# Softmax weights and residual tiles transposed by DMA, with scores in three PSUM banks

## The diff under test

In chunks 2 to 4, the normalised softmax weights of a unit (`e_sb`, 128 x 1024 bf16) are transposed by one DMA on SyncE's queue into `at_sb`, and AV waits for that DMA; the residual tile is transposed by another DMA on the same queue. Chunk 1 keeps TensorE's transposes, with `at_sb` laid out anew. Bank 7, free in those chunks, joins banks 5 and 6, so that the scores of successive units use (5, 6), (5, 7) and (6, 7). In those chunks the projection's bias is no longer added by a DMA that accumulates; it is loaded once to `brep_sb`, and VectorE adds it. For its room, the tanh buffers `tb` go from three to two. The normalisation is put within its slot and no longer a beat later. The core of the diff:

```diff
@@ -28,7 +28,7 @@
 NWGU = 4
 NRB = 4
 NX2 = 6
-NTB = 3
+NTB = 2
 NE = 3
 NAT = 3
 NSUB = 6
...
@@ -113,22 +113,19 @@
         def slot(self):
             k, u = self.k, self.u0 + self.k
             self.k += 1
-            if 0 <= k - 2 < NU:
+            if self.c == 0 and 0 <= k - 2 < NU:
                 put("AT", u - 2)
+            lo, hi = ((5, 6), (5, 7), (6, 7))[u % 3] if self.c > 0 else (5, 6)
             if k < NU:
-                put("S", u, 5)
+                put("S", u, lo, hi)
             if k >= 4 and k % 2 == 0:
                 put("AV", u - 4)
             if k < NU:
-                put("softmax", u, 5)
+                put("softmax", u, lo, hi)
             if 0 <= k - 1 < NU:
-                self.due = u - 1
-
-        def settle(self):
-
-            if self.due is not None:
-                put("norm", self.due)
-                self.due = None
+                put("norm", u - 1)
+                if self.c > 0:
+                    put("ATD", u - 1)
 
     def gu(c, m):
 
...
@@ -200,10 +197,13 @@
         yield
         put("ln1", c, t, pb)
         later(OUT, lambda: put("out1", c, t))
-        later(TR, lambda: between.append(("x2T", c, t, next_bank() if c == 0 else 7)))
+        if c == 0:
+            later(TR, lambda: between.append(("x2T", c, t, next_bank())))
+        else:
+            later(TR, lambda: put("x2D", c, t))
         if c > 0 and t < 2:
-            later(2, lambda: put("x0", c, t + 2))
-            later(7, lambda: put("bias", c, t + 2))
+            later(5, lambda: put("x0", c, t + 2))
+            later(14, lambda: put("bias", c, t + 2))
 
     att = Attn(0)
     due = 2
...
@@ -524,7 +531,11 @@
                 elif kind == "AV":
                     u = step[1]
                     claim(("AV", u), 4)
-                    t.wait_ge(free[7], got(("AT", u + 1), 7))
+                    if u < NU:
+                        t.wait_ge(free[7], got(("AT", u + 1), 7))
+                    else:
+                        for uu in (u, u + 1):
+                            t.wait_ge(d_at[uu % NAT], at_loads(uu))
                     if u % NU in (0, NPAIR):
                         t.wait_ge(free[7], got(("VT", unit(u)[1] // 2), 7))
                     for half, uu in enumerate((u, u + 1)):
...
@@ -571,9 +582,11 @@
                     _, c, m, b = step
                     gm = c * HC + m
                     a = 0 if kind == "G" else 1
-                    if m == 0 and a == 0:
+                    if m == 0 and a == 0 and c == 0:
                         xb = qbank["x2T", c, NTC - 1]
                         t.wait_ge(free[xb], got(("x2T", c, NTC - 1), xb))
+                    elif m == 0 and a == 0:
+                        t.wait_ge(d_x2, 16 * c * NTC)
                     if a == 0:
                         t.wait_ge(d_wgu[gm % NWGU], 16 * (gm // NWGU + 1))
                     x = xbuf((c + 1) % 2)
...
@@ -661,16 +674,25 @@
                     v.tensor_scalar_mul(QO_sb[:, j, c * CT:(c + 1) * CT],
                                         bank(b)[:, 0:CT], QSCALE).then_inc(free[b], 1)
                 elif kind == "softmax":
-                    _, u, b = step
-                    v.wait_ge(full[b + 1], got(("S", u), b + 1))
-                    v.tensor_reduce(
-                        nm_sb[:, u % 4, :],
-                        bank2(b).rearrange("p a (t u) -> p (a t) u", t=2),
-                        AX.X, ALU.max, negate=True).then_inc(s_max, 1)
+                    _, u, lo, hi = step
+                    v.wait_ge(full[lo], got(("S", u), lo))
+                    v.wait_ge(full[hi], got(("S", u), hi))
+                    if hi == lo + 1:
+                        v.tensor_reduce(
+                            nm_sb[:, u % 4, :],
+                            bank2(lo).rearrange("p a (t u) -> p (a t) u", t=2),
+                            AX.X, ALU.max, negate=True).then_inc(s_max, 1)
+                    else:
+                        v.tensor_reduce(
+                            nm_sb[:, u % 4, 2:4], bank(hi).rearrange("p (t u) -> p t u", t=2),
+                            AX.X, ALU.max, negate=True)
+                        v.tensor_reduce(
+                            nm_sb[:, u % 4, 0:2], bank(lo).rearrange("p (t u) -> p t u", t=2),
+                            AX.X, ALU.max, negate=True).then_inc(s_max, 1)
                 elif kind == "norm":
                     u = step[1]
-                    b = sbank[u] + 1
-                    v.wait_ge(free[b], got(("S", u), b))
+                    for b in sbank[u]:
+                        v.wait_ge(free[b], got(("S", u), b))
                     v.reciprocal(rr_sb[:, u % 4, :],
                                  sums_sb[:, u % 4, :]).then_inc(s_recip, 1)
                     v.wait_ge(s_recip, u + 1)
...
@@ -683,14 +705,24 @@
                     u = step[1]
                     v.wait_ge(full[7], got(("AT", u), 7))
                     v.tensor_copy(
-                        at_sb[:, u % NAT, :, :],
-                        bankB(7)[:, 0:1024].rearrange("p (x w) -> p x w", x=4)
+                        at_sb[:, u % NAT, :, :, :, :].rearrange("p h a b w -> p (h a b w)"),
+                        bankB(7)[:, 0:1024]
                     ).then_inc(free[7], 1)
                 elif kind == "ln1":
                     _, c, ti, b = step
-                    v.wait_ge(d_bias[proj_rb(c, ti)], 16 * x0_n[c, ti])
+                    if c == 0:
+                        v.wait_ge(d_bias[proj_rb(c, ti)], 16)
+                    else:
+                        v.wait_ge(s_bias, NTC * (c - 1) + ti + 1)
                     ln_head("LN1", c, ti, b, ("proj", c, ti), proj_rb(c, ti),
                             rb_sb[:, proj_rb(c, ti), :], 1.0)
+                elif kind == "bias" and step[1] > 0:
+                    _, c, ti = step
+                    if (c, ti) == (1, 0):
+                        v.wait_ge(d_brep, 16)
+                    r = rb_sb[:, proj_rb(c, ti), :]
+                    v.wait_ge(d_x0[proj_rb(c, ti)], 16 * x0_n[c, ti])
+                    v.tensor_tensor(r, r, brep_sb[:, :], ALU.add).then_inc(s_bias, 1)
                 elif kind == "out1":
                     _, c, ti = step
                     ln_tail("LN1", c, ti, proj_rb(c, ti), x2s_sb[:, x2_slot(c, ti), :])
...
@@ -790,15 +822,20 @@
                     s.activation(QO_sb[:, j, c * CT:(c + 1) * CT], bank(b)[:, 0:CT],
                                  AF.Copy, scale=QSCALE).then_inc(free[b], 1)
                 elif kind == "softmax":
-                    _, u, b = step
+                    _, u, lo, hi = step
                     s.wait_ge(s_max, u + 1)
-                    for x, (h, wt) in enumerate(HW):
-                        ex = s.activation(
-                            e_sb[:, u % NE, x, :], bank(b + h)[:, wt * 256:(wt + 1) * 256],
-                            AF.Exp, bias=nm_sb[:, u % 4, x:x + 1],
-                            accum_out=sums_sb[:, u % 4, x:x + 1])
-                        if wt == 1:
-                            ex.then_inc(free[b + h], 1)
+                    if u - NE >= NU:
+                        s.wait_ge(d_at[(u - NE) % NAT], at_loads(u - NE))
+
+                    for h, b in ((1, hi), (0, lo)) if (lo, hi) == (5, 7) else ((0, lo), (1, hi)):
+                        for wt in range(2):
+                            x = 2 * h + wt
+                            ex = s.activation(
+                                e_sb[:, u % NE, x, :], bank(b)[:, wt * 256:(wt + 1) * 256],
+                                AF.Exp, bias=nm_sb[:, u % 4, x:x + 1],
+                                accum_out=sums_sb[:, u % 4, x:x + 1])
+                            if wt == 1:
+                                ex.then_inc(free[b], 1)
                 elif kind == "AV":
                     u = step[1]
                     j, w = unit(u)
...
@@ -815,6 +852,9 @@
                     _, c, m, b = step
                     gm = c * HC + m
                     s.wait_ge(full[b], got(("GU", c, m), b))
+                    if gm >= NTB:
+                        old = ("GU", (gm - NTB) // HC, (gm - NTB) % HC)
+                        s.wait_ge(free[pair[old] + 1], got(old, pair[old] + 1))
                     s.activation(tb_sb[:, gm % NTB, :], bank(b)[:, 0:CT], AF.Tanh,
                                  scale=0.5 * FS).then_inc(s_tanh, 1)
                 elif kind == "lasth":
...
@@ -892,12 +932,14 @@
                         g.wait_ge(full[b], got(("Q", 3, 7), b))
                     g.dma_start(wd_sb[:, 8 * h:8 * h + 8, :],
                                 wd_d[:, 8 * h:8 * h + 8, :]).then_inc(d_wd[h], 16)
-                elif kind == "bias":
+                elif kind == "bias" and step[1] == 0:
                     _, c, ti = step
                     rb = proj_rb(c, ti)
                     g.wait_ge(d_x0[rb], 16 * x0_n[c, ti])
                     g.dma_start(rb_sb[:, rb, :], brep_d[:, :],
```

(57 more changed lines are left out.)

## What the kernel has to compute

```python
def attn(x):                       # x: 16384 x 1024
    q, (k, v) = x @ q_w.T, split(x @ kv_w.T)       # 16 heads of 64; one k, one v
    a = softmax(q_window @ k_window.T * 64**-0.5)  # windows of 256 tokens
    return concat_heads(a @ v_window) @ proj_w.T + proj_b
def ffn(x):                        # weights int8 / 127, hidden width 3072
    return (silu(x @ wg.T) * (x @ wu.T)) @ wd.T
x = layernorm(x + attn(x))
x = layernorm(x + ffn(x))
```

## The kernel as it stood

| | before |
|---|---|
| median of 3 runs | 735.24 us |
| profiled execution | 734.82 us, span of its slowest core 733.2 us |
| TensorE busy | 709.6 us (97%) |
| VectorE busy | 398.4 us (54%) |
| ScalarE busy | 252.0 us (34%) |
| GpSimd busy | 101.8 us (14%) |
| granted TensorE clock | 0.997 to 0.999 of full speed over the eight cores |
| moved by DMA | 91.21 MB, mean 124 GB/s |

### Its profile

How to read it: one execution, slowest core, us unless ns; L and a number is a source line. 1 busy time by engine, 2 the same in 40 slices (tenths; PEclk the granted TensorE clock), 3 DMA queues, 4 the chain that set the end, 5 groups by cost and what they waited for, 6 DMA issues and landing times.

```text
span 733.2 us, 12074 instructions; the slowest of 8 cores (731.6 to 733.2 us)
## 1 busy us (share of the span) xinstructions
PE 709.6 (97%) x4094; PEld 338.9 (46%) x4094; DVE 398.4 (54%) x817; ACT 252.0 (34%) x735; POOL 101.8 (14%) x204
## 2 busy tenths in 40 slices
PE   6999989999999999999999999999999999999996
PEld 3444434444444444444444444444444444444442
DVE  0677754777775234777684325877672324434223
ACT  1455643454443122545451213454441212111012
POOL 6002001112011011112111101111110102111000
PEclk9999999999999999999999999999999999999999
DMA  8999903335355004547155015346243105444011
GB/s 119 168 188 290 315 30 144 125 129 159 105 145 145 29 30 144 173 143 174 59 144 144 30 57 194 132 128 180 89 139 90 59 29 201 144 146 141 1 58 57
DMA packets 23674, 91.21 MB, mean 124 GB/s; under 512 B 2624, under 2 KB 2624, under 8 KB 22592
## 3 DMA queue, kind: packets, MB, share of 16 engines
q0 software_dynamic: 18864, 73.67, 36.7%
q1 hardware_dynamic: 4608, 16.52, 6.3%
q10 hardware_dynamic: 144, 0.26, 0.1%
HBM read 62.39 MB, written 8.39 MB: 97 GB/s over the span
## 4 chain that ended last, share of the span: by engine, by line
PE 86%; DVE 5%; DMA 3%; issue 3%; ACT 1%; POOL 1%; DVEq 0%; ACTq 0%; POOLq 0%
PE ps L427 46%; PE ps L600 21%; PE ps L551 8%; PE ps L519 4%; DMA xb<-xfc 3%; PE ps L503 2%; PE ps L534 2%; DVE nm L666 2%; PE ps L611 1%; PE ps L564 1%; DVE rb L628 1%; DVE eb L678 1%; ACT eb L796 1%; POOL hbuf L858 1%; PE ps L461 0%
## 5 line engine op out<-in xcount | busy, mean ns | idle before, releaser
L427 PE MATMUL ps<-xb,wgu_sb 128*128 128x512 bf16 x1536 | 341.0, 379 | 0.1
L427 PEld LDWEIGHTS ps<-xb,wgu_sb 128*128 128x128 bf16 x1536 | 146.0, 98 | 180.1 <-issue 11.0
L796 ACT ACTIVATE eb<-ps,nm 128x256 bf16<-128x256 f32 x256 | 118.0, 473 | 138.6 <-DVE nm L666 138.6
L600 PE MATMUL ps<-wdres,hbuf 128*128 128x512 bf16 x720 | 159.0, 379 | 0.0
L709 DVE SCALAR_TENSOR_TENSOR tb<-tb,ps 128x512 f32<-128x512 f32 x96 | 65.8, 685 | 87.6 <-ACT tb L818 87.5
L600 PEld LDWEIGHTS ps<-wdres,hbuf 128*128 128x128 bf16 x720 | 69.7, 98 | 82.0 <-issue 0.6
L777 ACT ACTIVATE x2s<-rb,ln 128x1024 bf16<-128x1024 f32 x31 | 35.6, 1149 | 161.3 <-DVE ln L633 161.3
L818 ACT ACTIVATE tb<-ps 128x512 f32<-128x512 f32 x96 | 57.2, 600 | 98.3 <-PE ps L427 97.8
L885 POOL DMA_DIRECT2D wgu_sb<-wgu x96 | 53.2, 559 | 238.6 <-PE ps L427 234.9
L714 DVE SCALAR_TENSOR_TENSOR hbuf<-tb,ps 128x512 bf16<-128x512 f32 x96 | 66.0, 688 | 25.4 <-PE ps L427 20.1
L666 DVE TENSOR_REDUCE nm<-ps 128x4 f32<-128x1024 f32 x64 | 77.8, 1215 | 2.8 <-PE ps L503 2.7
(11 more groups left out here) (79 smaller groups left out, 359.6 us busy)
## 6 DMA issues: line engine op xcount, KB each, us to landing
wgu_sb<-wgu POOLq DMA_DIRECT2D x96, 512.0 KB, 3.5
rb<-xtm SPq DMA_DIRECT2D x16, 512.0 KB, 7.0
rb<-brep POOLq DMA_DIRECT2D x16, 512.0 KB, 6.6
y<-rb SPq DMA_DIRECT2D x15, 512.0 KB, 2.6
wdres<-wd POOLq DMA_DIRECT2D x3, 2048.0 KB, 16.6
hbuf<-wq POOLq DMA_DIRECT2D x8, 256.0 KB, 15.5
wpsb<-wp POOLq DMA_DIRECT2D x2, 1024.0 KB, 41.1
xb<-xfc POOLq DMA_DIRECT2D x2, 512.0 KB, 9.3
```

The costliest lines, as they stand in the source:

```text
L427: last = t.matmul(out, lhs, rhs, start=i == 0, stop=i == len(pieces) - 1, tile_position=tpos)
L600: mm = t.matmul(bank(b + n)[:, 0:512], H_v[:, k, ti * 128:(ti + 1) * 128], wd_sb[:, k, n * 512:(n + 1) * 512], start=k == 0, stop=k == HC - 1)
L796: ex = s.activation(e_sb[:, u % NE, x, :], bank(b + h)[:, wt * 256:(wt + 1) * 256], AF.Exp, bias=nm_sb[:, u % 4, x:x + 1], accum_out=sums_ ...
```

## Measured

The kernel now needs 3.8% less time.

The kernel takes 707.33 us (median of 4 runs, 706.58 to 708.53) against 735.01 us (734.73 to 736.94) for the kernel before: 27.7 us faster, a ratio of 0.962 with a 95% interval of 0.9598 to 0.9641.

The account below looks back on a forecast made before the run. The prediction took the kernel as bound by TensorE, busy for 97% of the span. It took 22 + 5 = 27 us off 735 and charged 2 us for latency: 710 us, range 702 to 735.

Parts of the forecast that it names:

- softmax transposes: TensorE in chunks 2 to 4: removing 384 of 512 of these transposes, 8 in each of 48 slots, saves 22 us.
- residual tiles: TensorE: removing 96 of 128 residual transposes saves 5 us.
- the chain's shares: Chain of waits: softmax 3.5% and residual 1.0% of 733 us; three quarters of that are 19 and 5.5 us.
- the busy time: TensorE's busy spans: 39.0 and 9.8 us, three quarters of which are 29 and 7, but overlapping their neighbours.
- The new latency: Transposing DMA, wanted some 8 to 10 us after issue: should fit, with occasional waits behind residual loads; charged 2 us.
- the way to 770 us by a slow DMA: SyncE's queue: transposes of 10 to 12 us each stall AV matmuls and exponentials, about 770 us; chance of slower 0.19.
- the third score bank: Score banks: the third bank relieves waits that hardly exist; given no term in the sum.
- the bias adds: VectorE: gains twelve bias adds, but it is not the limit, so nothing in time.
- the 48 copies on VectorE that disappear: VectorE: loses 48 evictions, but it is not the limit, so that gives nothing.

## Review

### Why the prediction was right

**The main cause.** The change is faster because TensorE, busy for 97% of the span before and after, no longer does 480 transposes. Each group of eight held 0.45 us of TensorE's time in the chain of waits, end to end with the other matmuls; 60 groups make 27.0 us, and 27.7 were measured (735.01 to 707.33 us). What shows it outright is a kernel in which the softmax weights go by DMA and the scores use two banks, but TensorE does as many transposes of a constant that nobody reads: 728.5 us. The same kernel without these idle transposes took 711.0, so TensorE's time alone is worth 17.5 us there. What is missing from 48 x 0.45 = 21.6 shows up as shorter waits: with the idle transposes in place, TensorE's waits for a score bank fell from 5.2 to 2.4 us on the slowest core, and those for a transposing DMA from 1.8 to nothing. With the softmax weights truly back on TensorE the kernel took 731.0 us.

**The sum.** The prediction took 22 us for the softmax transposes and 5 for the residual tiles, weighing the chain's shares (19 and 5.5 us) against the busy time (29 and 7). The chain's pieces, 0.45 us a group, make 48 x 0.45 = 21.6 and 12 x 0.45 = 5.4. Busy time was too high because it counts spans that overlap those of the neighbours: a transpose is shown with 219 ns and a group of eight with 0.61 us, while the group holds 0.45 us of the chain, 56 ns for each. "TensorE: Matmul & The Clock Gate" of the Trainium skill, in "Part 4: PE-mode transpose", has about 275 ns for one in a kernel. The trace here has 219 ns for the span of one, and 56 ns as the price of one in a row of eight. The pitch of the attention slots, one behind every 24 gate and up matmuls, fell from 6.06 and 6.62 us to 5.61 and 6.17, which is the 0.45 itself. With the residual tiles back on TensorE the kernel took 716.5 us, beside 711.0 for the same kernel with them by DMA: 5.5.

**The new latency.** The prediction allowed a transpose 8 to 10 us from issue to use and 2 us of waits in all. The transposes of the softmax weights land after 3.0 us at the least, 3.8 in the median and 11.1 at the most, and one of 48 was waited for on the slowest core, for 2.1 us; that one had 11.1 - 2.1 = 9 us to spare. So the way to 770 us by a slow DMA, with 10 to 12 us for each transpose, did not come about. Nor did the latency cost 2 us on balance: in the three stages where attention is woven between the gate and up matmuls TensorE's waits fell from 4.9 us in all to 3.8, the new 2.1 included, because those on the normalisation (3.2 us) went. The danger is real in kind, though: with the bias transfers at their old places landings rose to 14.9 us on the slowest core, one such wait cost 5.9 us, and after it TensorE's granted clock was 0.50 of full speed for some 6 us.

**A step that failed: the third score bank.** The prediction said that it relieves waits that hardly exist; the kernel before waited 2.1 us for these banks. With the transposes gone, and scores left in two banks, the kernel took 711.0 us, 3.7 more than with three. TensorE then waits 5.2 us for the exponentials to leave a bank, and 0.6 us with three. Most of that wait was not there to be read: it comes with the shorter slots. Without the third bank 24 of the 27.7 us would have been left.

**A second one that was missed: where the bias goes.** The prediction took the bias adds as neutral on VectorE, and said nothing of the transfers. The adds are neutral: with the accumulating DMA back, but issued at the new, later places, the kernel took 707.3 us. With it at the old places it took 723.4 us, because bias transfer, residual load and weight load then start within 0.6 us of each other, and on the slowest core the three transposes that follow them land after 11.7 to 14.9 us. TensorE waited 13.1 us for these, and the half clock after each wait cost about 6.6 us more (an estimate from its matmuls there). What counts in this part of the change is that no bias transfer starts just ahead of a transpose, not that VectorE does the sum. "DMA: Bandwidth & Descriptors" of the Trainium skill, under "Queues, rings and completion order", says that an engine that moves data takes the rings it has work for in turn, a packet at a time; the trace agrees in so far as a transpose in SyncE's queue (3.0 us at best) is stretched by transfers that GpSimd issued. At one place the two kernels with bias transfers separate them: residual load and weight load start equally far ahead of the transpose in both, and it lands after 9.4 to 14.9 us on the eight cores with the bias transfer 3.65 us ahead, and after 7.2 to 8.1 us with it 4.25 us behind. No run separates the shares of the residual load and the weight load.

**The waits and copies around the transposes.** The prediction gave the 48 copies on VectorE that disappear no value. Putting the softmax weights back on TensorE costs 2.4 us beyond the idle transposes (731.0 against 728.5), for the copies, the wait on the normalisation and bank 7 together. That was small, but not nothing. No run puts the third tanh buffer or the later normalisation back alone.

That 710 came so close to 707.3 is in part luck. The main term was sized rightly, but two parts of the change that its sum gave nothing (the third bank, and the bias kept away from the loads) prevent losses of about 4 and 16 us. For a change without them the sum would have been the same, and wrong by as much.

### What to carry to other kernels

On an engine that is busy all the time, price an instruction by its piece in the chain of waits or by the change in the pitch of the slots, and not by its busy span. Taking work off that engine shortens the period in which every other engine must free its buffers and every transfer must land: look again at waits that were small before, and see whether the stage needs one more buffer. Where a transfer has a deadline, write down which other transfers are issued in the microseconds ahead of it, and move those that can go elsewhere: starting the bias transfers 8 us later was worth 16 us here. A late transfer can cost TensorE twice, by the wait and by the half clock behind it.

### What the runs showed of the hardware

A 128 x 1024 bf16 transpose inside SBUF by DMA takes SyncE 1.2 us to issue and lands after 3.0 us at best and 3.8 in the median, next to weight loads on the same engines, which is close to the 2.7 us of a plain 512 KB store. But it is dear for the DMA engines: the 60 transposes moved 32.25 - 16.52 = 15.7 MB in 63360 packets and raised the share of SyncE's queue from 6.3% to 22.5%, that is by 0.225 x 706.7 - 0.063 x 733.2 = 113 us, or 7.2 us per MB; the plain loads and stores of that queue took 46.2 us for 16.52 MB before, 2.8 us per MB (the sum takes it that they took no longer after). The Trainium skill ("Advanced Engine Details and Errata", "X-Bar Transpose (TRN2)") calls such transposes as fast as regular DMAs; in this trace a megabyte occupies the engines 2.6 times as long, beside other transfers that share them.
